# The end of the last attention layer, the first normalisation and the relation table as one pipeline

**Trace summary.** The page is one execution under the profiler, slowest core; times in us unless marked ns, Lnnn a source line. Parts: engine busy times, 40 slices in busy tenths (PEclk is TensorE's granted clock), DMA queues, the critical chain, the costliest instruction groups (busy, mean ns, idle before and its releaser), DMA issues. The chain is left out here.

```text
span 8719.0 us, 216584 instructions
## 1 busy us (share of the span) xinstructions
PE 6232.1 (71%) x46667; PEld 5301.9 (61%) x46668; DVE 5783.0 (66%) x19880; ACT 2948.4 (34%) x10036; POOL 5928.2 (68%) x6281
## 2 busy tenths in 40 slices
PE   4788888888688888888778888888836344444443
PEld 2677777777477777777657777777733333333332
DVE  4777778888677778888857777788874333333334
ACT  1444444444344444444344444444423000000000
POOL 1777777776377777777457777777712777777775
PEclk6999999999699999999879999999967555555555
DMA  3444444443244444444234444444416111111111
GB/s 105 109 111 111 112 112 115 115 115 99 77 110 111 112 112 113 115 114 115 73 100 110 112 111 113 114 115 114 115 47 249 27 26 26 26 26 26 26 26 33
DMA packets 1049367, 806.48 MB, mean 92 GB/s; under 512 B 235969, under 2 KB 935054, under 8 KB 1048194
## 3 DMA queue, kind: packets, MB, share of 16 engines
q1 hardware_dynamic: 831726, 428.89, 16.9%
q0 software_dynamic: 200704, 360.13, 16.9%
q10 hardware_dynamic: 15764, 4.80, 0.2%
HBM read 713.91 MB, written 79.13 MB: 91 GB/s over the span
## 5 line engine op out<-in xcount | busy, mean ns | idle before, releaser
L880 POOL DMA_INDIRECT ring<-table,index x4692 | 4435.7, 945 | 1833.4 <-issue 1748.4
L1603 POOL DMA_INDIRECT rows<-rel_table,index x1564 | 1476.6, 944 | 622.7 <-issue 375.3
L1688 PE MATMUL bank<-rows,hot_r 128*128 x3328 | 817.1, 427 | 1151.5 <-POOLq L1593 1111.1
L1279 DVE TENSOR_TENSOR acc<-acc,bank 128x130 f32 x4992 | 1416.7, 284 | 257.2 <-PE bank L973 35.7
L973 PE MATMUL bank<-msg,ring 128*128 128x130 f32 x9984 | 1464.0, 287 | 56.1 <-DVE acc L1279 48.5
L1079 ACT ACTIVATE xs<-ring 128x128 f32 x4992 | 1131.1, 298 | 1056.8 <-POOLq L870 871.4
L1688 PEld LDWEIGHTS bank<-rows,hot_r 128*128 128x128 f32 x3328 | 741.0, 328 | 1228.3 <-issue 1228.3
L1120 ACT ACTIVATE zl<-bank 128x512 f32<-128x512 f32 x1248 | 745.2, 597 | 1770.6 <-PE bank L943 1724.7
L943 PE MATMUL bank<-hotT,xlw 128*128 128x128 f32 x9984 | 1340.7, 278 | 0.0
L956 PE MATMUL bank<-zl,slide 128*32 128x128 f32 x9984 | 1338.8, 278 | 0.0
L973 PEld LDWEIGHTS bank<-msg,ring 128*128 128x128 f32 x9984 | 1253.0, 193 | 95.8 <-DVE acc L1279 67.9
(11 more groups left out here) (202 smaller groups left out, 3965.5 us busy)
## 6 DMA issues: line engine op xcount, KB each, us to landing
xlw<-table SPq DMA_DIRECT2D x4992, 64.0 KB
ring<-table,index POOLq DMA_INDIRECT x4692
rel_table<-prod SPq DMA_DIRECT2D x98, 512.0 KB, 3.1
rows<-rel_table,index POOLq DMA_INDIRECT x1564
table<-xl SPq DMA_DIRECT2D x147, 128.0 KB, 1.8
mask_in<-masks SPq DMA_DIRECT2D x624, 24.1 KB
link_in<-chains SPq DMA_DIRECT2D x312, 0.5 KB
masks<-mask SPq DMA_DIRECT2D x1, 2509.0 KB
```

What stands on the lines that cost most here:

```text
L880: nc.gpsimd.indirect_dma_start(tiles[:, q % RING * GROUP + s, :], None, table, bass.IndirectOffsetOnAxis(ap=index[:, q * GROUP + s:q * GRO ...
L1279: nc.vector.tensor_tensor(a, a, ps_s[s // 2][:, s % 2, :, :].rearrange("p h f -> p (h f)"), ALU.add).then_inc(acc_done, 1)
L1603: nc.gpsimd.indirect_dma_start(rows[:, q % RING * GROUP + s, :], None, rel_table, bass.IndirectOffsetOnAxis(ap=index[:, q * GROUP + s:q * ...
L1688: done = nc.tensor.matmul(ps_s[i % 4][:, s, :], hot[:, i, s, :], rows[:, bass.ds(ats[s], 1), :].rearrange("p a f -> p (a f)"), start=True, ...
```

**Old kernel.**

| stretch | from | to | what runs |
|---|---|---|---|
| finish of the last layer | 6433.04 | 6492.17 | VectorE in passes over parts, ScalarE's exponentials between |
| scaling of the mean, load of x | 6492.17 | 6509.54 | VectorE 3.43 us, then 13.25 us of waiting for x |
| first normalisation | 6509.54 | 6551.45 | five passes of 6.69 us by VectorE after the sum with x, also 6.69 us |
| wait for the weights, clearing | 6551.93 | 6559.63 | loads; VectorE clears the sums in 5.34 us from 6553.34 |
| relation table | 6559.63 | 6699.52 | 98 stores of 512 KB; TensorE, ScalarE and VectorE feed them |
| gather and sums by relation | 6699.52 | 8664.09 | GpSimd issues a gather each 1.25 us |
| second normalisation, output | 8664.09 | 8719.0 | VectorE, then the store |

**Computes.**

```python
def _gat_layer(x, src, dst, W, b, a, Wr):
    xl = (x @ W + b).reshape(-1, H, F)
    s = jax.nn.leaky_relu(xl[dst] + xl[src], SLOPE)
    logits = jnp.einsum('ehf,hf->eh', s, a)
    ...
    out = jax.ops.segment_sum(xl[src] * alpha[:, :, None], dst, num_segments=N)
    out = out + (x @ Wr)[:, None, :]
    out = jax.nn.elu(out)
    return out.mean(axis=1)
...
    x = _layernorm(x + _L0_gnn_ref(x, edge_index, L0_gnn_W, L0_gnn_b, L0_gnn_attn, L0_gnn_Wr), axis=-1)
    x = _layernorm(x + _L1_gnn_ref(x, L1_gnn_weight, src, dst, edge_type_16), axis=-1)
```

**Patch.** The three separate pieces become one block, in which the nodes go through in nine parts that end at the pairs of `REL_ENDS`. VectorE does the passes of finish and normalisation for a part at a time; ScalarE takes the squares, the roots and `x - 1`; the factor for the mean of the heads is folded into the sum with `x`. A part whose rows are normalised is turned and multiplied while later parts are still in work. TensorE turns `h` itself, without the copy by ScalarE before. Of the four banks of a pair ScalarE now evicts three and VectorE one. `x`, the weights and the indices are loaded at the start of the block, and VectorE clears the sums at its end. The loops over pairs are written out. `ELU`'s working area, `x`, the gathered rows and their one-hots share one buffer `room`.

```diff
+ENDS = [8, 16, 24, 32, 40, 45, 49]
+PARTS = len(ENDS)
+FIN = 2 + 3 * PARTS
+REL_ENDS = [2, 7, 14, 22, 30, 37, 43, 47, 49]
+REL_PARTS = len(REL_ENDS)
...
@@ -1135,8 +1138,6 @@
                 layer(l)
                 boundary(l)
             layer(LAYERS - 1)
-            for c in range(PARTS):
-                exponent(LAYERS - 1, c)
...
         @block.sync
         def _(sp):
-            sp.dma_start(index[:, :], d["codes"]).then_inc(weights_loaded, 16)
+            sp.wait_ge(fin, ENDED + 2)
+            for c in range(REL_PARTS):
+                w = nodes_of(c)
+                whole = min(w.stop, WINDOWS - 1)
+                sp.dma_start(xt[:, w.start:whole, :], x[w.start * P:whole * P, :].rearrange("(w p) f -> p w f", p=P)).then_inc(x_in[1 if c >= 2 else 0], 16)
+            sp.dma_start(xt[0:LAST, WINDOWS - 1, :], x[(WINDOWS - 1) * P:NODES, :]).then_inc(x_in[1], 16)
             for a in range(2):
                 sp.dma_start(wrel[a * D:a * D + D, :, :], Wrel.rearrange("r d f -> d r f")).then_inc(weights_loaded, 16)
-
-            def store(j, b):
+            sp.dma_start(index[:, :], d["codes"]).then_inc(weights_loaded, 16)
+            for j in range(PAIRS):
                 for a in range(2):
...
+                    if a == 0:
+                        sp.wait_ge(prod_first, (j + 1) * 2)
+                    else:
+                        sp.wait_ge(prod_act, j + 1)
+                        sp.wait_ge(prod_dve, j + 1)
+                    sp.dma_start(rel_table[(j * 2 + a) * (P * RELS):(j * 2 + a + 1) * (P * RELS), :].rearrange("(p r) f -> p (r f)", r=RELS),
+                                 prod[:, j % 2, a, :]).then_inc(stored[j % 2], 16)
...
+            def lower(c):
+                act.wait_ge(x_in[1 if c >= 2 else 0], 32 if c < 2 else 16 * (REL_PARTS - 1))
+                nc.scalar.activation(xt[:, nodes_of(c), :], xt[:, nodes_of(c), :], ACT.Copy, bias=-1.0).then_inc(x_low, 1)
+            def exponent(c):
+                act.wait_ge(elu_in, PARTED + c + 1)
+                part = low[:, nodes_of(c), :, :].rearrange("p w h f -> p (w h f)")
+                nc.scalar.activation(part, part, ACT.Exp).then_inc(elu_exp, 1)
+            def square(c):
+                act.wait_ge(centered, c + 1)
+                nc.scalar.activation(low[:, nodes_of(c), 0, :], hv[:, nodes_of(c), :], ACT.Square).then_inc(squared, 1)
+            def root(c):
+                act.wait_ge(var_ready, c + 1)
+                nc.scalar.activation(var[:, nodes_of(c)], var[:, nodes_of(c)], ACT.Sqrt).then_inc(std_ready, 1)
+            def turned(j):
+                act.wait_ge(hT_ps, TURNED + j + 1)
+                if j >= 2:
                     act.wait_ge(prod_ps[1], (j - 1) * 2)
...
+                nc.scalar.activation(hT[:, j % 2, :], ps_hT[j % 2], ACT.Copy).then_inc(hT_ready, 1)
+            def evict(j):
+                if j >= 2:
+                    act.wait_ge(stored[j % 2], KEPT[j % 2] + j // 2 * 32)
                 for n in range(2):
                     act.wait_ge(prod_ps[0], j * 2 + n + 1)
...
+                    nc.scalar.activation(prod[:, j % 2, 0, n * 512:n * 512 + 512], banks[2 + n][:, :], ACT.Copy).then_inc(prod_first, 1)
+                    if n == 0:
+                        act.wait_ge(prod_ps[1], j * 2 + 1)
+                        nc.scalar.activation(prod[:, j % 2, 1, 0:512], banks[4][:, :], ACT.Copy).then_inc(prod_act, 1)
...
+            def turned_and_evicted(pairs):
+                for j in pairs:
+                    turned(j)
+                    if j >= 1:
+                        evict(j - 1)
+            for c in range(REL_PARTS + 3):
+                q = quarters(c - 3)
+                turned_and_evicted(q[0])
+                if c < REL_PARTS:
+                    lower(c)
+                    exponent(c)
+                turned_and_evicted(q[1])
+                if 1 <= c <= REL_PARTS:
+                    square(c - 1)
+                turned_and_evicted(q[2])
+                if 2 <= c <= REL_PARTS + 1:
+                    root(c - 2)
+                turned_and_evicted(q[3])
+            evict(PAIRS - 1)
...
         @block.tensor
         def _(pe):
...
+            def turn(j):
+                if j == 0 or part_of(j) != part_of(j - 1):
+                    pe.wait_ge(node_done, part_of(j) + 1)
+                if j >= 2:
+                    pe.wait_ge(hT_ready, TURNED + j - 1)
+                nc.tensor.transpose(ps_hT[j % 2], h[:, j * 2 * D:j * 2 * D + 2 * D], k["ident"][:, :]).then_inc(hT_ps, 1)
+            def project(j):
+                pe.wait_ge(hT_ready, TURNED + j + 1)
                 for n in range(2):
                     for a in range(2):
                         half = slice(a * D, a * D + D)
-                        if not first:
-                            pe.wait_ge(prod_ready[a], j * 2 + n - 1)
-                        nc.tensor.matmul(banks[2 + 2 * a + n][:, :], hT[half, b, :], wrel[half, n * 8:n * 8 + 8, :].rearrange("p r f -> p (r f)"),
+                        if j >= 1 and a == 0:
+                            pe.wait_ge(prod_first, j * 2 + n - 1)
+                        if j >= 1 and a == 1 and n == 0:
+                            pe.wait_ge(prod_act, j)
+                        if j >= 1 and a == 1 and n == 1:
+                            pe.wait_ge(prod_dve, j)
+                        nc.tensor.matmul(banks[2 + 2 * a + n][:, :], hT[half, j % 2, :], wrel[half, n * 8:n * 8 + 8, :].rearrange("p r f -> p (r f)"),
                                          start=True, stop=True).then_inc(prod_ps[a], 1)
             pe.wait_ge(weights_loaded, 48)
...
         @block.vector
         def _(dve):
...
+            nc.vector.memset(xt[:, WINDOWS - 1, :], 0.0).then_inc(fin, 1)
+            nc.vector.memset(zeros[0:1, :], 0.0).then_inc(fin, 1)
+            nc.vector.tensor_scalar(rden[:, :, :], av[:, :, :, D], 1e-30, None, ALU.max).then_inc(fin, 1)
+            dve.wait_ge(fin, ENDED + 3)
+            nc.vector.reciprocal(rden[:, :, :], rden[:, :, :]).then_inc(fin, 1)
+            dve.wait_ge(fin, ENDED + 4)
+            FIRST = ENDED + 4
+            SCALED, ADDED, POSITIVE, SUMMED, MIXED, TOTAL, MEAN, VAR, ROOT = range(9)
+            at = [[0] * 9 for _ in range(REL_PARTS)]
+            count = [FIRST]
+            def mark(c, what):
+                count[0] += 1
+                at[c][what] = count[0]
+            def wide(c):
+                return [P, 2 * len(pairs_of(c)), D]
+            def scale(c):
+                nc.vector.tensor_tensor(num[:, nodes_of(c)], num[:, nodes_of(c)],
+                                        rden[:, nodes_of(c), :].unsqueeze(3).to_broadcast([P, 2 * len(pairs_of(c)), HEADS, D]), ALU.mult).then_inc(fin, 1)
+                mark(c, SCALED)
+            def residual(c):
+                dve.wait_ge(fin, at[c][SCALED])
+                nc.vector.tensor_tensor(num[:, nodes_of(c)], num[:, nodes_of(c)],
+                                        hv[:, nodes_of(c), :].unsqueeze(2).to_broadcast([P, 2 * len(pairs_of(c)), HEADS, D]), ALU.add).then_inc(fin, 1)
+                mark(c, ADDED)
+            def negative(c):
+                dve.wait_ge(fin, at[c][ADDED])
+                nc.vector.tensor_scalar(low[:, nodes_of(c)], num[:, nodes_of(c)], 0.0, None, ALU.min).then_inc(elu_in, 1)
+            def positive(c):
+                dve.wait_ge(elu_exp, PARTED + c + 1)
+                part = low[:, nodes_of(c)].rearrange("p w h f -> p (w h) f")
+                nc.vector.scalar_tensor_tensor(out=part, in0=num[:, nodes_of(c)].rearrange("p w h f -> p (w h) f"), scalar=0.0, in1=part,
+                                               op0=ALU.max, op1=ALU.add).then_inc(fin, 1)
+                mark(c, POSITIVE)
+            def heads(c):
+                dve.wait_ge(fin, at[c][POSITIVE])
+                nc.vector.tensor_tensor(hv[:, nodes_of(c)], low[:, nodes_of(c), 0, :], low[:, nodes_of(c), 1, :], ALU.add).then_inc(fin, 1)
+                mark(c, SUMMED)
+            def mix(c):
+                dve.wait_ge(fin, at[c][SUMMED])
+                dve.wait_ge(x_low, c + 1)
+                nc.vector.scalar_tensor_tensor(out=hv[:, nodes_of(c)], in0=hv[:, nodes_of(c)], scalar=1.0 / HEADS, in1=xt[:, nodes_of(c)],
+                                               op0=ALU.mult, op1=ALU.add).then_inc(fin, 1)
+                mark(c, MIXED)
+            def total(c):
+                dve.wait_ge(fin, at[c][MIXED])
+                nc.vector.tensor_reduce(mean[:, nodes_of(c)], hv[:, nodes_of(c)], AX_X, ALU.add).then_inc(fin, 1)
+                mark(c, TOTAL)
+                dve.wait_ge(fin, at[c][TOTAL])
+                nc.vector.tensor_scalar(mean[:, nodes_of(c)], mean[:, nodes_of(c)], 1.0 / D, None, ALU.mult).then_inc(fin, 1)
+                mark(c, MEAN)
+            def center(c):
+                dve.wait_ge(fin, at[c][MEAN])
```

(123 more changed lines are left out.)

88 lines of the change are left out of this document (29 added, 59 removed).

**Outcome.** Run time went down by 0.57%.

The changed kernel takes 8688.97 us (median of 4 executions, 8675.55 to 8690.98) against 8735.27 us before (median of 4); ratio 0.9943, 95% interval 0.9931 to 0.9956. That is 46 us less. The forecast was 8655 us, 80 us less, with 8638 us to 8682 us as the range: the direction is right, the size is little more than half of it, and the time lies 7 us above the range.

A forecast was written before the change was run, and what follows sets the result against it. Stores were taken to bound the overlapped stage, ScalarE the tightest engine: first store 6460, gather near 6594 with stores alone, 6619 with 10 us of starving and holes from waits, 80 us earlier. Forecast 8655 us, range 8638 to 8682.

The forecast's parts named there:

- Nothing behind the first gather changes: From first relation-table gather to the end: gather and last normalisation stay as they are, so the kernel gains what the gather gains.
- First store near 6460: Start of the table's stores: VectorE needs about 20 to 25 us before part 0's rows are normalised; 6565.69 before the change.
- With holes from waits in order: Overlapped stage up to the first gather: waits in order put that gather at 6619, 80 us earlier than before.
- 134 us of stores: From first store to first gather: stores neither fewer nor faster, about 134 us; as only limit, gather near 6594.
- 10 us of starving: Stores' stretch: early parts come too slowly, VectorE needing some 20 us for eight pairs against 21.6 us of stores; 10 us added.
- the holes: Overlapped stage: time lost to waits in order, 15 us left after stores and starving, with the first gather at 6619.
- ScalarE as the tightest engine: Merged stage: evictions 101 us, exponentials 12, squares and x - 1 12, table loads 20; 145 us, 135 of it after 6460.
- The rival, TensorE at half clock: Table's matmuls: clock stays 0.50, a pair takes 3.79 us, 49 pairs 210 us, gather 6710, kernel 8745 us; chance of slower 0.02.

**Why the prediction was right in direction and wrong in size.**

**The main cause, and what shows it.** Before, the finish of the last layer, the normalisation and the table followed one another, and the stores bounded the table (DMA 0.97 busy). The change overlaps them, so the first store comes 91.7 us earlier after the last attention sum (41.0 instead of 132.7 us). But 45.4 us are given back while the table is stored (179.2 instead of 133.8 us), because VectorE's and ScalarE's queues each hold the passes over one part and the evictions of another (an eviction is the copy of a product out of PSUM) in a fixed order that makes them stand for one another. The evidence is that order alone moves the time. The stage, from the start of the merged block to the first gather, took 219.6 us. It took 210.0 us when the next part's rows were scaled before this part's last evictions and ScalarE's passes were moved too, with no work left out (two table loads more), and 194.4 us when the evictions were also spread singly between the passes. Taking work away did not move it: without the 13 table loads (16.7 us), the square root replaced by a copy, it took 219.0 us, with a bank more per pair moved from ScalarE to VectorE 219.8 us, with a second PSUM bank behind VectorE's eviction 220.9 us. Of the 45.4 us the two new orders won back 20.5 (the stretch of the stores fell from 179.2 to 158.7 us); what holds the rest is not shown.

**Nothing behind the first gather changes.** Right: 2019.2 us after, 2019.5 us before, and the gain of the kernel, 46.3 us, is that of the stage.

**First store near 6460 (us from the start of the span), that is 27 us after the last sum.** Too early by 14 us. The passes were sized well: the first part's rows were turned by TensorE at 6459.1. But the copy of them out of PSUM is ScalarE's, and ScalarE stood from 6460.5 at the exponential of the fourth part, for which VectorE was ready only at 6466.6; TensorE waited 9.0 us for that copy, its first pair then took 3.58 us (1.99 at full clock), and ScalarE evicted it only behind a square, a table load and a root, from 6473.7. The first store started at 6475.3. The prediction had no term for this wait.

**"With holes from waits in order" the first gather at 6619.** This is the step that failed. The mechanism was in the sum, but too small: 134 us of stores behind 6460, 10 us of starving, and what is left for the holes, 15 us: 159 us together (6460 to 6619). It measured 179.2 us, so the two terms of 25 us were 45.4 us. The 10 us rested on VectorE getting through eight pairs in some 20 us, less than the 21.6 us of their stores; in the run two rounds with eight pairs each took 29.7 and 28.5 us, in which VectorE stood at its evictions for TensorE (63.1 us over the whole stretch). With the evictions spread singly the same two rounds, from last pass to last pass, took 25.7 and 24.5 us. The late start and this stretch are 14 + 20 = 34 us, all that the forecast missed by (186 us forecast from the last sum to the gather, 220.2 measured).

**ScalarE as the tightest engine, 145 us of work.** Right as a sum of durations, wrong as a limit. The durations in the stage add up to 146.5 us, but copies in a row start each 0.48 us and last 0.60, so that the engine is busy for 129.3 us of 220, and taking all 13 loads of the table out changed nothing. By the Trainium skill ("ScalarE: Activation LUTs", What ACT_TABLE_LOAD costs) a switch of the table costs 1283 ns and a drain of about 1380 ns more. The trace agrees on the first, 1283 ns, and shows no such drain here: a square ended at 6456.78, the load started at 6456.79 and the root at 6458.09.

**The rival, TensorE at half clock.** The strongest case against the forecast was a clock that stays at half, with the gather at 6710 and the kernel at 8745 us. It came in part. From the first store to the gather the granted clock was 0.90 on average against 0.99 before, and behind an idle time of 4.00 us two pairs' matmuls took 3.64 and 3.79 us instead of 1.99. TensorE was busy 130.5 us in that stretch instead of 111.6. The clock does not explain what the first new order won: with the next part's rows scaled earlier it was 0.90 again, TensorE was busy 135.6 us, and the stage was 9.7 us shorter. With the evictions spread the clock was 0.96, and 1.00 from 6562 to 6600, but TensorE's busy time stayed at 129.4 us, so the clock alone does not account for it. How much of the last 15.5 us (210.0 to 194.4) came through the clock was not separated. The Trainium skill ("TensorE: Matmul & The Clock Gate", Part 1: The HAM clock gate) says that the clock follows how busy the array has recently been; the rows agree in kind, 0.99 with TensorE busy 111.6 of 133 us and 0.82 in the first round with 19.9 of 28, though in the changed kernel it was also 1.00 from 6564 to 6589 with 17.3 of 25 us busy.

**What stays open.** Even spread, the stores' stretch takes 158.7 us (6474.29 to 6632.97) against 133.8 us where only evictions feed them; DMA is at 0.63 in its first 28 us and at 0.87 from 6562 us on. How much of that is the part size, the two store buffers (ScalarE waited 33.6 us for them there, 15.5 in the changed kernel) or the clock was not tried. Nor was it separated how much of the 9.7 and the 15.5 us comes from VectorE's order and how much from ScalarE's. ScalarE's order alone, exponential and square later, gave 221.6 us, at a clock of 0.83 in the stores' stretch instead of 0.90; VectorE's alone was not tried.

**What to carry to other kernels.**

When two stages are merged into one pipeline over queues that work in order, the sum of each queue's work is only the floor: go through one round and ask, for each item that waits, what ready work stands behind it, and give every handover between queues at least one item of slack; put short items that others wait for (evictions, a copy out of PSUM) singly between long passes rather than in bunches. If no engine is at capacity and the wait times go round in a ring, do not expect much from less work in one engine or one buffer more: here both, and ScalarE's order alone, left the stage at 219.0 to 221.6 us, and new orders in both queues took it to 210.0 and 194.4. A wait that the trace shows as long is no proof of what it is worth: here 12 us of waits at one line vanished and the stage took 2 us more.

**What was unexpected of the hardware.**

- ScalarE's copies of a 128x512 bank last 0.60 us each, but in a row they start each 0.48 us, so the sum of durations (146.5 us) overstated its busy time (129.3 us) by 13%.
- Switching ScalarE between exponential and root cost 1.28 us for the load and nothing measurable beside it, and leaving out all 13 in a pipeline with waits gained 0.6 us.
- In the pipeline TensorE's clock was 0.82 to 0.89 of full in the first rounds, with waits of some 4 us in them, and TensorE's recorded busy time was 130.5 us for matmuls that took 111.6 us before. With the evictions spread the clock was 0.96 and the busy time still 129.4 us: it holds more than the clock.
